# Flamingo block with gated cross attention and a top-2 expert layer: both layer norms folded into the products behind them

## The chip, the cores and the metric

One core of one Trainium2 chip. The metric is the device time in microseconds (us) of one execution, median of several runs. Engines as the profile calls them: PE (TensorE; PEld is its weight loads), DVE (VectorE), ACT (ScalarE), POOL (GpSimd), SP (SyncE, which issues the DMAs).

## What is computed

64 sequences of 256 tokens of width 256, each with a context of 77 rows; 4 heads of 64; 8 experts, of which 2 are used per token, all in f32:

```
x = x + tanh(g_xattn) * xattn(layernorm(x), ctx)
x = x + tanh(g_ffn) * ffn(layernorm(x))

layernorm(x) = (x - mean) / sqrt(var + 1e-5)
xattn: q = rms_norm(x @ Wq, qn_w); k, v = split(ctx @ Wkv); k = rms_norm(k, kn_w)     per head
       softmax(q k^T / 8) v, then @ Wfc + fc_b
ffn:   logits = x @ Wr^T; w = softmax of the top 2; each token goes to its 2 experts (x @ We[e]),
       an expert takes at most 97 tokens of a sequence (later ones dropped); sum of w * expert output
```

## The kernel before

The work is cut into 32 pairs of sequences: 512 tokens in four tiles of 128 rows (x_sb, 128 x 4 x 256). Every f32 operand of a large product is split into a high and a low part (ACT copies the high part out of PSUM, DVE subtracts it to get the low part), and a product is three matmuls for each 128 rows of contraction (`product`, L302). The weights are split once, at the start (`weights_hi` on ACT, `weights_lo` on DVE).

There is no scheduler: each engine's order is written out by hand. A pair goes through three stages, and in each step three pairs are in work at once: f (front: norm, k, v, q, attention), p (the pair before: output projection, residual, second norm, router), and m (the one before that: experts). A step has 16 slots (`slot(k, m, p, f)`), in each of which PE does one expert product of m (`moe`, 6 matmuls of 512 columns) and, between them, the work of p and f. The first two steps (`fill`) have no m, and the first no p. Then come one step, a hardware loop of 14 passes with two steps each, and three last steps.

The parts around the change:
- First norm: DVE's `ln1` (bn_stats, bn_aggr, var + eps, L742), POOL's `ln1` raises to the power -0.5 (rstd1, L408), DVE's `ln1_shift` makes -mean * rstd, ACT's `ln1` writes the normed rows xn1 (four activations, L513), PE's `x_transpose` (L1079) waits for them, and for DVE to have read banks A and B (`x1_done`). Second norm: the same with `residual` (L760), `ln2`, `ln2_shift`, xn2 and `x2_transpose` (L1151).
- Attention: q's squares are summed by PE, `q_mean` on DVE adds eps (q_ve), POOL raises to -0.5 (q_r), DVE's `row_max` makes s_bias, ACT the exps, DVE the inverses p_inv, POOL's `normalise` scales probs, PE transposes them, ACT and DVE split pT (`pT_part`), PE's `attend` takes pT and v.
- Router: DVE's `route(p, 1)` (second choice) ends with the instructions gap, eq, rank, first, mask, both, and stands in DVE's order right before the pT subtractions. `gates` follows them. ACT's `router_exp` takes the exponential of gap.
- POOL: `finish_tile` sums ACT's expert outputs (a_sum) and adds DVE's (y). After `normalise` of the last tile it goes on with `finish_tile(m, 2)`.
- First pair: the parts of We are made on ACT in slots 7 and 8, on DVE in slots 8 and 12.

Of the kernel before, what the change touches and what calls it, by code (L numbers as in the profile page):

```python
# [20 lines left out]
ALU = mybir.AluOpType  # L21
# [3 lines left out]
P = 128  # L25
# [44 lines left out]
def build(nc, x, ctx_in, g_xattn, g_ffn, Wq, Wkv, Wfc, fc_b, qn_w, kn_w, Wr, We, out):  # L70
    es = ExitStack()
    with es:  # L72
# [23 lines left out]
        minus_half = sb("minus_half", [P, 2 * 8])  # L96
        tanh_g = sb("tanh_g", [P, 2])
# [17 lines left out]
        rstd1 = sb("rstd1", [P, T])  # L115
        shift1 = sb("shift1", [P, T])
        xn1 = sb("xn1", [P, T, D])
# [28 lines left out]
        shift2 = sb("shift2", [P, T])  # L146
        xn2 = sb("xn2", [P, T, D])
# [42 lines left out]
        ROUTE_HALF, GAP_STEP, ROUTE_STEPS = 7, 9, 14  # L190
# [7 lines left out]
        setup_v = sem("setup_v")  # L198

# [9 lines left out]
        rstd1_done = sig("rstd1_done", 1)  # L209
        shift1_done = sig("shift1_done", 1)  # L210
        xn1_done = sig("xn1_done", T)
# [42 lines left out]
        shift2_done = sig("shift2_done", 1)  # L254
        xn2_done = sig("xn2_done", T)
# [9 lines left out]
        GATE_STEPS = 8  # L265
# [25 lines left out]
        STAGE0_USERS = 3  # L291

# [40 lines left out]
        def _(sp):  # L333
            def load(pair):

                for used in (xb_done, xn1_done, cT_ps):
                    sp.wait_ge(used.sem, used.before(pair, 2))
                    sp.sem_inc(waits_alone, 1)
# [50 lines left out]
        def _(pool):  # L389
# [3 lines left out]
            pool.memset(minus_half[:], -0.5).then_inc(const_ready, 1)  # L393
            for e in range(E):
                pool.memset(first_weight[:, e:e + 1], float(E - e)).then_inc(const_ready, 1)
            pool.wait_ge(const_ready, 4 + E)
# [60 lines left out]
            def slots(m, p, f):  # L457
                if f:
                    ln1(f)
# [34 lines left out]
        def _(act):  # L494
# [26 lines left out]
            def ln2(p):  # L521
                act.wait_ge(shift2_done.sem, shift2_done.at(p))
                act.wait_ge(x2T_ps.sem, x2T_ps.before(p))
                for t in range(T):
                    nc.scalar.activation(xn2[:, t], x1[:, p.parity, t], ACT.Identity,  # L525
                                         scale=rstd2[:, t:t + 1], bias=shift2[:, t:t + 1]
                                         ).then_inc(xn2_done.sem, 1)
# [83 lines left out]
            def slot(k, m, p, f):  # L611
# [8 lines left out]
                if k == 3:  # L620
                    if f:
                        ln1(f)
                        kv(f, 0)
                    if m:
                        experts(m, k)
                if k == 4:
                    if f:
                        xT_part(f, 0)
                        xT_part(f, 1)
                        kv(f, 1)  # L630
                    if p:
                        ln2(p)
# [46 lines left out]
            def fill():  # L679
                for f, p in ((Pair(0, 0), None), (Pair(0, 1), Pair(0, 0))):  # L680
                    for k in range(SLOTS):
# [5 lines left out]
                        if k in (7, 8) and p is None:  # L687
                            weights_hi([FRONT_WEIGHTS + k - 7])
# [37 lines left out]

# [551 lines left out]
```

## Time and profile before

| | us |
|---|---|
| median of 3 runs | 1505.57 |
| the runs | 1491.66, 1505.6, 1505.57 |
| the profiled execution, its time | 1491.66 |
| its span, first to last instruction | 1489.9 |
| granted PE clock, mean over the span | 0.983 of full |

The rows below are of the profiled execution. Times in a timeline count from the start of the span; a row merges like instructions that follow each other, "x6" is their number, and in brackets stands the time that the engine was idle before, and what released it. PE's matmuls are pipelined, so neighbouring rows overlap.

### The profile page before, as it was taken

Reading aid. Unit: us, or ns where it says so; the run is one execution under the profiler, and the core shown is the slowest. Engines: PE = TensorE matmul, PEld = TensorE weight load, DVE = VectorE, ACT = ScalarE, POOL = GpSimd, SP = SyncE. Lnnn points to the kernel's source line nnn. Section 1 sums busy time; section 2 is a strip of 40 time slices with the busy share of each in tenths; the row PEclk is TensorE's granted clock in tenths of the full one; section 3 lists DMA queues with packets and bytes.
Section 4 is the critical chain, followed back from the end, with each engine's and each line's share of the span. In section 5 each row is a group of like instructions: output and inputs, shape, how many; then the busy total and the mean of one; then the engine's idle time right before and its main releaser. Section 6 shows DMA issues by size and latency. Waiting matters only on the chain. (4 is left out here: it accounts for less than half of the span.)

```text
span 1489.9 us, 30216 instructions
## 1 busy us (share of the span) xinstructions
PE 1428.1 (96%) x8320; PEld 1192.5 (80%) x8320; DVE 1076.6 (72%) x3085; ACT 889.7 (60%) x2536; POOL 766.9 (51%) x915
## 2 busy tenths in 40 slices
PE   5899999999999999999999999999999999999998
PEld 4688887878888887888888878787887878878876
DVE  5667767777777677767777777777776777677764
ACT  6546666656566566566556566565566566566552
POOL 3335455445555445555545555445654554554554
PEclk8689999999999999999999999999999999999999
DMA  4000000000000000000000000000000000000000
GB/s 144 19 1 34 33 25 17 33 26 33 33 15 25 31 28 33 33 12 29 26 33 33 33 7 33 26 33 33 33 7 33 26 33 33 33 8 33 8 21 22
DMA packets 29021, 42.76 MB, mean 29 GB/s; under 512 B 4672, under 2 KB 12288, under 8 KB 28928
## 3 DMA queue, kind: packets, MB, share of 16 engines
q1 hardware_dynamic: 28928, 41.90, 8.2%
q14 instruction: 81, 0.66, 0.1%
q8 instruction: 12, 0.20, 0.1%
HBM read 25.11 MB, written 16.78 MB: 28 GB/s over the span
## 5 line engine op out<-in xcount | busy, mean ns | idle before, releaser
L305 PE MATMUL bkM<-we,x2T 128*128 128x512 f32 x3072 | 789.7, 398 | 1.1 <-DVE acc_v L933 1.1
L305 PEld LDWEIGHTS bkM<-we,x2T 128*128 128x128 f32 x3072 | 555.3, 189 | 111.3 <-DVE acc_v L933 1.8
L606 ACT ACTIVATE a_out<-bkM,gate 128x256 f32<-128x256 f32 x512 | 216.2, 478 | 170.9 <-PE bkM L305 166.5
L450 POOL TENSOR_TENSOR a_sum<-a_sum,a_out 128x256 f32<-128x256 f32 x256 | 190.5, 744 | 112.6 <-ACT a_out L606 93.9
L933 DVE SCALAR_TENSOR_TENSOR acc_v<-bkM,gate,acc_v 128x256 f32<-128x256 f32 x384 | 185.6, 483 | 36.8 <-PE bkM L305 27.0
L406 POOL TENSOR_TENSOR rstd<-ve,minus_half 128x4 f32<-128x4 f32 x64 | 64.9, 1014 | 256.5 <-DVE ve L740 256.5
L406 POOL TENSOR_TENSOR q_r<-q_ve,minus_half 128x16 f32<-128x16 f32 x32 | 93.2, 2912 | 135.0 <-DVE q_ve L816 135.0
L517 ACT ACTIVATE xn<-x_sb,shift,rstd 128x256 f32<-128x256 f32 x128 | 66.6, 592 | 112.0 <-DVE shift L749 112.0
L437 POOL TENSOR_TENSOR probs<-probs,p_inv 128x308 f32<-128x308 f32 x128 | 90.5, 718 | 78.9 <-DVE p_inv L831 78.9
L406 POOL TENSOR_TENSOR k_r<-k_ve,minus_half 77x8 f32<-77x8 f32 x32 | 52.3, 1635 | 121.8 <-DVE k_ve L789 121.8
L455 POOL TENSOR_TENSOR y<-a_sum,acc_v 128x256 f32<-128x256 f32 x128 | 94.0, 734 | 10.9
L450 POOL TENSOR_TENSOR a_sum<-a_out 128x256 f32<-128x256 f32 x128 | 94.3, 737 | 3.9 <-ACT a_out L606 3.9
L416 POOL TENSOR_TENSOR xb<-x_sb,bias_g 128x256 f32<-128x256 f32 x128 | 94.0, 746 | 0.0
L933 DVE SCALAR_TENSOR_TENSOR acc_v<-bkM,gate,x 128x256 f32<-128x256 f32 x128 | 61.8, 483 | 27.8 <-PE bkM L305 22.7
L305 PE MATMUL bkF<-pT,vz 77*128 77x256 f32 x384 | 60.2, 295 | 21.0 <-DVE pT L729 21.0
L566 ACT ACTIVATE probs<-bkA,s_bias,q_r 128x77 f32<-128x77 f32 x128 | 51.5, 414 | 44.0 <-DVE s_bias L826 44.0
L305 PEld LDWEIGHTS bkF<-pT,vz 77*128 77x128 f32 x384 | 53.8, 197 | 25.7 <-issue 23.3
L525 ACT ACTIVATE xn<-x,shift,rstd 128x256 f32<-128x256 f32 x128 | 66.4, 596 | 0.6 <-DVE shift L749 0.6
L1114 PEld LDWEIGHTS bkE<-head_ones,q_sq 128*128 128x128 f32 x512 | 61.9, 191 | 4.0 <-issue 1.5
L1114 PE MATMUL bkE<-head_ones,q_sq 128*128 128x2 f32 x512 | 59.0, 246 | 1.1 <-DVE kn L795 1.1
L305 PEld LDWEIGHTS bkA<-wfc,oT 128*128 128x128 f32 x384 | 50.0, 193 | 9.2 <-DVE oT L729 7.7
L305 PE MATMUL bkD<-wkv,cT 128*77 128x512 f32 x192 | 51.0, 402 | 6.1 <-DVE wkv L720 6.1
(162 smaller groups left out, 2784.8 us busy)
## 6 DMA issues: line engine op xcount, KB each, us to landing
x_sb<-in_x SPq DMA_DIRECT2D x32, 512.0 KB, 3.6
out<-y SPq DMA_DIRECT2D x64, 256.0 KB, 2.0
ctx_sb<-in_ctx SPq DMA_DIRECT2D x32, 154.0 KB
stage<-in_L_ffn_We SPq DMA_DIRECT2D x2, 1024.0 KB, 6.9
stage<-in_L_xattn_Wkv SPq DMA_DIRECT2D x1, 512.0 KB, 6.3
stage<-in_L_xattn_Wq SPq DMA_DIRECT2D x1, 256.0 KB, 6.5
stage<-in_L_xattn_Wfc SPq DMA_DIRECT2D x1, 256.0 KB, 4.4
bias_bc<-in_L_xattn_fc_b SPq DMA_DIRECT2D x1, 128.0 KB, 5.4
```

Source lines behind the costliest of these rows:

```text
L305: mm = nc.tensor.matmul(out, l, r, start=(i == 0), stop=(i == len(terms) - 1))
L406: return nc.gpsimd.tensor_tensor(dst, src, minus_half[0:parts, 0:n], ALU.pow)
L416: nc.gpsimd.tensor_tensor(xb[:, t], x_sb[:, f.parity, t], bias_g[:], ALU.add).then_inc(xb_done.sem, 1)
L437: nc.gpsimd.tensor_tensor(pr, pr, p_inv[:, t].unsqueeze(2).to_broadcast([P, H, LK]), ALU.mult).then_inc(probs_done.sem, 1)
L450: nc.gpsimd.tensor_tensor(a, o[:, 0] if i == 1 else a, o[:, i], ALU.add).then_inc(a_summed.sem, 1)
L455: nc.gpsimd.tensor_tensor(y[:, t], a, acc_v[:, t], ALU.add).then_inc(y_done[t].sem, 1)
L517: nc.scalar.activation(xn1[:, t], x_sb[:, f.parity, t], ACT.Identity, scale=rstd1[:, t:t + 1], bias=shift1[:, t:t + 1]).then_inc(xn1_done. ...
L525: nc.scalar.activation(xn2[:, t], x1[:, p.parity, t], ACT.Identity, scale=rstd2[:, t:t + 1], bias=shift2[:, t:t + 1]).then_inc(xn2_done.se ...
L566: ins = nc.scalar.activation(probs[:, t, h * LK:(h + 1) * LK], s_bank[t][:, h * LK:(h + 1) * LK], ACT.Exp, scale=q_r[:, t, h:h + 1], bias= ...
L606: ins = nc.scalar.activation(a_out[:, t % 2, (e // 4) * 2 + i], bkM[1][:, i * D:(i + 1) * D], ACT.Copy, scale=gate[:, m.parity, t, e:e + 1])
L933: nc.vector.scalar_tensor_tensor(out=acc_v[:, t], in0=bkM[0][:, i * D:(i + 1) * D], scalar=gate[:, m.parity, t, e:e + 1], in1=src, op0=ALU ...
L1114: mm = pe.matmul(ssq_ps[:, c0:c0 + 2], q_sq[:, m, t * P:(t + 1) * P], head_ones[:], start=True, stop=True)
```

## The change

The mean of a row goes out of a product if the mean over the contraction is taken off each column of the weights first: Wq, Wr and We are centred once, in place, in the staging tile. PE multiplies them with a matrix of 1/256 (full f32), DVE subtracts the result. So the raw rows are transposed. The scale of the first norm cancels in q's rms norm except for its epsilon: q_ve becomes ssq/64 + eps * (var + eps). The scale of the second is put on the gap of the two best logits (ahead of the exponential) and on the gates; the choice of experts doesn't need it. Both shifts, both xn tiles, POOL's first power and their semaphores go. The centring of Wq and Wr stands in the first pair before the k/v product, that of We in slots 13 and 14, and both parts of We are now made there.

```diff
@@ gpsimd
-            def ln1(f):
-                pool.wait_ge(var1_done.sem, var1_done.at(f))
-                pool.wait_ge(xn1_done.sem, xn1_done.before(f))
-                pow_m_half(rstd1[:], ve1[:], T, P).then_inc(rstd1_done.sem, 1)
...
             def ln2(p):
                 pool.wait_ge(var2_done.sem, var2_done.at(p))
-                pool.wait_ge(xn2_done.sem, xn2_done.before(p))
+                pool.wait_ge(gate_chain.sem, gate_chain.before(p))
@@ scalar
+                    if n in (WQ, WR, WE):
+                        act.wait_ge(centred, {WQ: CENTRED_WQ, WR: CENTRED_WR, WE: CENTRED_WE}[n])
...
-            def ln1(f):
-                act.wait_ge(shift1_done.sem, shift1_done.at(f))
-                act.wait_ge(xT_ps.sem, xT_ps.before(f))
-                for t in range(T):
-                    nc.scalar.activation(xn1[:, t], x_sb[:, f.parity, t], ACT.Identity,
-                                         scale=rstd1[:, t:t + 1], bias=shift1[:, t:t + 1]
-                                         ).then_inc(xn1_done.sem, 1)
...
-                        if k in (7, 8) and p is None:
-                            weights_hi([FRONT_WEIGHTS + k - 7])
+                        if k == 13 and p is None:
+                            weights_hi(range(FRONT_WEIGHTS, len(weights)))
@@ vector
+            def centre_front():
+                for n, (ps, w) in ((WQ, (bkM[0][:, 0:D], stage[:, 0, 0:KC * D])),
+                                   (WR, (bkM[1][:, 0:E], stage_r[:].rearrange("p k e -> p (k e)")))):
+                    dve.wait_ge(mean_ps, CENTRED_WQ if n == WQ else CENTRED_WR)
+                    width = ps.shape[-1]
+                    nc.vector.tensor_tensor(chunked(w, width), chunked(w, width),
+                                            ps.unsqueeze(1).to_broadcast([P, KC, width]), ALU.subtract
+                                            ).then_inc(centred, 1)
+            def centre_experts():
+                for c in range(WE_CHUNKS):
+                    dve.wait_ge(mean_ps, CENTRED_WR + c + 1)
+                    cols = slice(c * 512, (c + 1) * 512)
+                    for k in range(KC):
+                        nc.vector.tensor_tensor(stage[:, 1 - k, cols], stage[:, 1 - k, cols], bkM[c % 2][:],
+                                                ALU.subtract).then_inc(centred, 1)
...
-                nc.vector.tensor_scalar(q_ve[:], ssq_ps, 1.0 / DH, EPS, ALU.mult, ALU.add
-                                        ).then_inc(q_ve_done.sem, 1)
+                dve.wait_ge(var1_done.sem, var1_done.at(f))
+                nc.vector.scalar_tensor_tensor(
+                    out=q_ve[:].rearrange("p (t h) -> p t h", h=H), in0=ssq_ps.rearrange("p (t h) -> p t h", h=H),
+                    scalar=1.0 / DH, in1=ve1[:].unsqueeze(2).to_broadcast([P, T, H]), op0=ALU.mult, op1=ALU.add
+                ).then_inc(q_ve_done.sem, 1)
...
                 if i == 1:
                     did(nc.vector.tensor_tensor(gap[:], top[:, 1], top[:, 0], ALU.subtract))
+                    after()
+                    dve.wait_ge(rstd2_done.sem, rstd2_done.at(p))
+                    did(nc.vector.tensor_tensor(gap[:], gap[:], rstd2[:], ALU.mult))
                     assert steps[0] == GAP_STEP
...
                 did(nc.vector.reciprocal(w_top[:, 0], den[:]))
                 dve.wait_ge(gate_chain.sem, gate_chain.at(p, 2))
+                did(nc.vector.tensor_tensor(w_top[:, 0], w_top[:, 0], rstd2[:], ALU.mult))
+                dve.wait_ge(gate_chain.sem, gate_chain.at(p, 3))
...
+                            centre_front()
                             weights_lo(range(UNGATED))
...
-                        if k in (8, 12) and p is None:
-                            weights_lo([FRONT_WEIGHTS + (k == 12)])
+                        if k == 13 and p is None:
+                            centre_experts()
+                            weights_lo(range(FRONT_WEIGHTS, len(weights)))
@@ tensor
+            def mean(out, parts):
+                for i, w in enumerate(parts):
+                    mm = pe.matmul(out, row_mean[:], w, start=(i == 0), stop=(i == len(parts) - 1))
+                mm.then_inc(mean_ps, 1)
+            def mean_experts():
+                for k in range(KC):
+                    pe.wait_ge(stage_in[WE + k], 16)
+                for c in range(WE_CHUNKS):
+                    pe.wait_ge(centred, CENTRED_WR + (max(c - 1, 0)) * KC)
+                    mean(bkM[c % 2][:], [stage[:, 1 - k, c * 512:(c + 1) * 512] for k in range(KC)])
...
             def x_transpose(f):
-                pe.wait_ge(xn1_done.sem, xn1_done.at(f))
+                pe.wait_ge(x_in[f.parity], 16 * f.half + 16)
                 pe.wait_ge(x1_done.sem, x1_done.before(f))
...
             def x2_transpose(p, k):
-                pe.wait_ge(xn2_done.sem, xn2_done.at(p))
+                pe.wait_ge(x1_done.sem, x1_done.at(p))
                 pe.wait_ge(o_lo.sem, o_lo.at(p))
...
+                        if k == 1 and p is None:
+                            mean_front()
+                        if k == 14 and p is None:
+                            mean_experts()
```

Where instructions move. DVE, second half of the routing of a pair in a loop step, before (the parts of mask added up are `both`, pT is the transposed probabilities):

```order
L831 RECIPROCAL p_inv<-p_sum 128x4 [waits exp_done]
L871 TENSOR_REDUCE top<-lg 128x4 [waits top2]
L874 TENSOR_TENSOR gap<-top 128x4 [waits top2]
L876 TENSOR_TENSOR eq<-lg,top 128x32
L878 TENSOR_TENSOR rank<-eq,first_weight 128x32 [waits top2]
L880 TENSOR_REDUCE first<-rank 128x4 [waits top2]
L882 TENSOR_TENSOR mask<-rank,first 128x32 [waits top2]
```

And after:

```order
L815 RECIPROCAL p_inv<-p_sum 128x4 [waits exp_done]
L855 TENSOR_REDUCE top<-lg 128x4 [waits top2]
L858 TENSOR_TENSOR gap<-top 128x4 [waits top2]
L861 TENSOR_TENSOR gap<-gap,rstd 128x4 [waits rstd2_done,top2]
L863 TENSOR_TENSOR eq<-lg,top 128x32
L865 TENSOR_TENSOR rank<-eq,first_weight 128x32 [waits top2]
L867 TENSOR_REDUCE first<-rank 128x4 [waits top2]
L869 TENSOR_TENSOR mask<-rank,first 128x32 [waits top2]
```

One multiplication of gap by rstd, with a wait for gap ahead of it, stands between gap and eq; the rest keeps its order.

DVE, from the inverses to the last low part of pT in the first pair, before:

```order
L831 RECIPROCAL p_inv<-p_sum 128x4 [waits exp_done] x4
L723 SCALAR_TENSOR_TENSOR we<-stage,tanh_g,we 128x2048 [waits hi_ready]
L729 TENSOR_TENSOR pT<-bkA,pT 77x4x128 [waits pT_hi]
L729 TENSOR_TENSOR pT<-bkB,pT 77x4x128 [waits pT_hi]
L729 TENSOR_TENSOR pT<-bkD,pT 77x4x128 [waits pT_hi]
L729 TENSOR_TENSOR pT<-bkE,pT 77x4x128 [waits pT_hi]
```

And after:

```order
L815 RECIPROCAL p_inv<-p_sum 128x4 [waits exp_done] x4
L720 TENSOR_TENSOR pT<-bkA,pT 77x4x128 [waits pT_hi]
L720 TENSOR_TENSOR pT<-bkB,pT 77x4x128 [waits pT_hi]
L715 TENSOR_TENSOR stage<-stage,bkM 128x512 [waits mean_ps]
L715 TENSOR_TENSOR stage<-stage,bkM 128x512
...
L695 SCALAR_TENSOR_TENSOR we<-stage,tanh_g,we 128x2048 [waits hi_ready] x2
L720 TENSOR_TENSOR pT<-bkD,pT 77x4x128 [waits pT_hi]
L720 TENSOR_TENSOR pT<-bkE,pT 77x4x128 [waits pT_hi]
```

Eight subtractions (the two rows with stage stand four times) and both low parts of We, the first of which stood ahead of the row maxima, now lie between the second and the third low part of pT.

PE, the start of the first pair, after (before, the first wkv row followed the ctx rows):

```order
L1060 MATMUL bkE<-ident,ctx_sb 128x77 x3
L1066 MATMUL bkM<-stage,row_mean 128x256 [waits stage_in1]
L1066 MATMUL bkM<-stage,row_mean 128x256
L1066 MATMUL bkM<-stage_r,row_mean 128x8 [waits stage_in3]
L1066 MATMUL bkM<-stage_r,row_mean 128x8
L301 MATMUL bkD<-wkv,cT 77x512 [waits cT_lo,setup_v,stage_used]
```

The means of Wq and Wr, which wait for the loads of these weights, stand ahead of the first k/v product.

## Rows read from the trace of the kernel before

**Rows 1.** The page, busy us of each engine (share of the span) xinstructions.

```profile
PE 1428.1 (96%) x8320; PEld 1192.5 (80%) x8320; DVE 1076.6 (72%) x3085; ACT 889.7 (60%) x2536; POOL 766.9 (51%) x915
```

**Rows 2.** Waits of the whole span: engine, line, waited for: us in total, times, longest.

```profile
ACT probs L566 <- DVE s_bias L826: 44.0, 32, 2.0
...
PE bkF L305 <- DVE pT L729: 21.0, 32, 0.7
...
PE bkA L1084 <- ACT xn L517: 10.9, 15, 0.9
```

**Rows 3.** Timeline of PE, 700 to 795: start, us, what.

```profile
700.55 4.40 PE L305 MATMUL bkM<-we,x2T 128*128 128x512 f32 x18
...
744.89 4.40 PE L305 MATMUL bkM<-we,x2T 128*128 128x512 f32 x18
...
753.20 0.94 PE L305 MATMUL bkF<-pT,vz 77*128 77x256 f32 x6 [0.68 <-DVE pT L729]
...
768.77 0.65 PE L1084 MATMUL bkA<-ident,xn 128*128 128x128 f32 x4 [0.92 <-ACT xn L517]
...
790.53 4.41 PE L305 MATMUL bkM<-we,x2T 128*128 128x512 f32 x18
```

**Rows 4.** Timeline of DVE, end of the routing of the same pair.

```profile
749.42 0.66 DVE L874 TENSOR_TENSOR gap<-top 128x4 f32<-128x4 f32 x1
750.00 0.18 DVE L876 TENSOR_TENSOR eq<-lg,top 128x32 f32<-128x32 f32 x1
750.21 0.60 DVE L878 TENSOR_TENSOR rank<-eq,first_weight 128x32 f32<-128x32 f32 x1
...
751.07 0.56 DVE L882 TENSOR_TENSOR mask<-rank,first 128x32 f32<-128x32 f32 x1
751.67 0.19 DVE L888 TENSOR_TENSOR both<-mask 128x32 bf16<-128x32 f32 x1
...
752.38 0.68 DVE L729 TENSOR_TENSOR pT<-bkB,pT 77x512 fp32r<-77x512 f32 x1
```

**Rows 5.** Timeline of POOL, the same stretch.

```profile
749.36 0.70 POOL L437 TENSOR_TENSOR probs<-probs,p_inv 128x308 f32<-128x308 f32 x1 [0.26 <-DVE p_inv L831]
750.02 0.75 POOL L450 TENSOR_TENSOR a_sum<-a_out 128x256 f32<-128x256 f32 x1
750.85 1.61 POOL L450 TENSOR_TENSOR a_sum<-a_sum,a_out 128x256 f32<-128x256 f32 x2
752.54 0.72 POOL L455 TENSOR_TENSOR y<-a_sum,acc_v 128x256 f32<-128x256 f32 x1
```

**Rows 6.** Timeline of DVE, the loop turn behind it.

```profile
759.89 0.69 DVE L729 TENSOR_TENSOR oT<-bkC,oT 128x512 fp32r<-128x512 f32 x1 [2.29 <-issue]
...
766.48 0.69 DVE L767 TENSOR_TENSOR x<-bkB,xb 128x512 f32<-128x512 f32 x1
```

**Rows 7.** Timelines of PE, ACT and DVE in the first two pairs.

```profile
10.66 2.85 PE L305 MATMUL bkD<-wkv,cT 128*77 128x512 f32 x6 [6.13 <-DVE wkv L720]
...
33.76 1.14 PE L1132 MATMUL bkA<-ident,probs 128*77 128x128 f32 x4 [1.63 <-POOL probs L437]
...
41.96 1.62 PE L305 MATMUL bkF<-pT,vz 77*128 77x256 f32 x6 [0.22 <-DVE pT L729]
...
12.19 0.22 ACT L506 ACTIVATE wr<-stage_r 128x16 fp32r<-128x16 f32 x1
...
26.09 2.01 ACT L508 ACTIVATE we<-stage,tanh_g 128x2048 fp32r<-128x2048 f32 x1
...
9.38 1.22 DVE L720 TENSOR_TENSOR wkv<-stage,wkv 128x1024 fp32r<-128x1024 f32 x1 [0.87 <-ACT wkv L506]
...
36.39 2.32 DVE L723 SCALAR_TENSOR_TENSOR we<-stage,tanh_g,we 128x2048 fp32r<-128x2048 f32 x1
...
56.08 0.16 DVE L749 SCALAR_TENSOR_TENSOR shift<-mv,rstd 128x4 f32<-128x4 f32 x1 [1.12 <-POOL rstd L406]
```

**Rows 8.** Busy by stretch, 36 to 40 us; behind POOL the granted PE clock.

```profile
36.00:40.00 4.00, 1.53 (x7) 1.15 (x7) 3.70 (x5) 1.68 (x5) 2.72 (x1) 0.50 0.00 0
```

More of the change, by code:

```diff
@@ L334, in load @@
             def load(pair):
-                for used in (xb_done, xn1_done, cT_ps):
+                for used in (xb_done, xT_ps, cT_ps):
                     sp.wait_ge(used.sem, used.before(pair, 2))
@@ L625, in slot @@
                         experts(m, k)
[L626 to L632, printed above, removed]
+                if k == 4 and f:
+                    xT_part(f, 0)
+                    xT_part(f, 1)
+                    kv(f, 1)
                 if k == 5 and m:
@@ L725, in weights_lo, with layernorm_stats @@
                                                        op1=ALU.subtract).then_inc(stage_used, 1)
+            def centre_front():
[13 more added lines that the diff above has]
+                                                ALU.subtract).then_inc(centred, 1)
             def lo(dst, src, hi):
                 return nc.vector.tensor_tensor(dst, src, hi.bitcast(F32), ALU.subtract)
-            def layernorm_stats(pair, src, stats, mv, ve, stats_done, var_done, tiles):
+            def layernorm_stats(pair, src, stats, mv, ve, stats_done, var_done, tiles, unit=1.0):
                 for t in tiles:
@@ L739, in layernorm_stats @@
                     dve.wait_ge(var_done.sem, var_done.at(pair, T))
-                    nc.vector.tensor_scalar(ve[:], mv[:, :, 1], EPS, None, ALU.add).then_inc(var_done.sem, 1)
+                    if unit == 1.0:
+                        nc.vector.tensor_scalar(ve[:], mv[:, :, 1], EPS, None, ALU.add).then_inc(var_done.sem, 1)
+                    else:
+                        nc.vector.tensor_scalar(ve[:], mv[:, :, 1], EPS, unit, ALU.add, ALU.mult
+                                                ).then_inc(var_done.sem, 1)
             def ln1(f):
                 dve.wait_ge(x_in[f.parity], 16 * f.half + 16)
-                dve.wait_ge(xn1_done.sem, xn1_done.before(f))
-                layernorm_stats(f, x_sb[:, f.parity], stats1, mv1, ve1, stats1_done, var1_done, range(T))
-            def shift(mv, rstd, dst):
-                return nc.vector.scalar_tensor_tensor(out=dst, in0=mv[:, :, 0], scalar=-1.0, in1=rstd[:],
-                                                      op0=ALU.mult, op1=ALU.mult)
-            def ln1_shift(f):
-                dve.wait_ge(rstd1_done.sem, rstd1_done.at(f))
-                shift(mv1, rstd1, shift1[:]).then_inc(shift1_done.sem, 1)
-            def ln2_shift(p):
-                dve.wait_ge(rstd2_done.sem, rstd2_done.at(p))
-                shift(mv2, rstd2, shift2[:]).then_inc(shift2_done.sem, 1)
+                layernorm_stats(f, x_sb[:, f.parity], stats1, mv1, ve1, stats1_done, var1_done, range(T), EPS)
             def residual(p, i):
@@ L763, in residual @@
                 if i == 0:
-                    dve.wait_ge(xn2_done.sem, xn2_done.before(p))
+                    dve.wait_ge(rstd2_done.sem, rstd2_done.before(p))
                 dve.wait_ge(v_added.sem, v_added.before(p, 2))
@@ L956, in slot @@
                         experts(m, k)
-                if k == 3:
-                    if p:
-                        ln2_shift(p)
-                    if f:
-                        kv(f, 0)
+                if k == 3 and f:
+                    kv(f, 0)
                 if k == 4:
@@ L1077, in ctx_transpose, with mean_front @@
                 tr.then_inc(cT_ps.sem, 1)
+            def mean(out, parts):
+                for i, w in enumerate(parts):
+                    mm = pe.matmul(out, row_mean[:], w, start=(i == 0), stop=(i == len(parts) - 1))
+                mm.then_inc(mean_ps, 1)
+            def mean_front():
+                pe.wait_ge(stage_in[WQ], 16)
+                mean(bkM[0][:, 0:D], [stage[:, 0, k * D:(k + 1) * D] for k in range(KC)])
+                pe.wait_ge(stage_in[WR], 16 * KC)
+                mean(bkM[1][:, 0:E], [stage_r[:, k] for k in range(KC)])
+            def mean_experts():
[4 more added lines that the diff above has]
+                    mean(bkM[c % 2][:], [stage[:, 1 - k, c * 512:(c + 1) * 512] for k in range(KC)])
             def x_transpose(f):
-                pe.wait_ge(xn1_done.sem, xn1_done.at(f))
+                pe.wait_ge(x_in[f.parity], 16 * f.half + 16)
                 pe.wait_ge(x1_done.sem, x1_done.before(f))
```

48 lines of the change are left out of this document (16 added, 32 removed).

## The prediction

> **What bounds the kernel now.** I read the page's busy shares first. PE is busy 96% of the span, no other engine above 72% [rows 1]. So time taken off VectorE (DVE), ScalarE (ACT) or GpSimd (POOL) is worth only what it takes off a wait of PE. Next the list of waits, for PE alone: apart from the first microseconds it waits at two places, 32 times for pT, about 0.66 us each, and 15 times for xn [rows 2]. Then PE's own timeline over three pairs, from one expert product to the same one of the next pair: 744.89 - 700.55 = 44.34 us for a pair without the wait for xn, 790.53 - 744.89 = 45.64 us for one with it [rows 3]. The second kind comes at every turn of the hardware loop (13 turns back, two pairs in each pass): DVE stands still 2.29 us with nothing to wait for before its first subtraction of the pass [rows 6], the chain stats, rstd, shift, xn comes late, and PE idles 0.92 us at the transposes of xn. The wait for pT is in every pair, 0.68 us.
>
> Then DVE and POOL around that wait. The last microseconds before it are one chain on DVE: gap, eq, rank, first, mask, both, then two subtractions pT, after whose second PE starts (752.38 + 0.68 = 753.06, PE at 753.20) [rows 3, 4]. Three small instructions of it are long: gap 0.66, rank 0.60, mask 0.56, while eq and both of like size take 0.18 and 0.19. Laid beside POOL's timeline, each long one ends where a POOL instruction ends: gap at 750.08 (POOL's probs 750.06), rank at 750.81 (a_sum 750.77), mask at 751.63 (the first of the pair of a_sums that starts at 750.85 and runs 1.61) [rows 4, 5]. DVE instructions with two operands in SBUF stand until POOL's running one is through, and POOL's sequence here is back to back. The chain moves in steps of one POOL instruction, about 0.84 us from end to end.
>
> **The change, part by part.**
>
> 1. *The xn chain goes.* PE transposes the raw rows, and waits for the loaded block and for the residual sum of the pair before, which reads the same banks. At a loop turn that sum ends at 766.48 + 0.69 = 767.17 [rows 6], PE wanted its transposes at 768.77 - 0.92 = 767.85 [rows 3]: no new wait, 0.7 us to spare. DVE's standstill stays, as the loop does, with a small wait of PE at the output projection. So of 1.30 us per turn I take 1.15: 13 x 1.15 = **-15 us**. Ends: 0 (another DVE result late in its place) and 13 x 1.30 = -17.
>
> 2. *ACT loses 8 activations per pair, POOL one power.* Worth nothing by itself: PE doesn't wait for them elsewhere. The exps that lead to pT start when DVE's s_bias comes (32 waits, 44.0 us in all [rows 2]), which hangs on POOL's power q_r behind PE's q squares, and none of these moves. q_ve becomes a two-operand form, but with one operand in PSUM: 0.
>
> 3. *One multiplication more in route, between gap and eq.* It reads gap and rstd, both in SBUF, and waits for gap. Gap ends at 750.08; the new one can't start before about 750.12, when POOL's a_sum (from 750.02) is running, so it ends near 750.8. eq follows at once, as it does now behind gap. rank then meets the second a_sum, mask the third, and both starts about 752.6 where it starts at 751.67 now: one POOL step later, 0.85 us, for an instruction that would take 0.16 to 0.2 alone. PE stands behind it with everything queued (attention, experts, the next pair), so it is paid in full in each of the 30 pairs in which routing, attention and expert sums run together: 30 x 0.85 = **+25.5 us**. Ends: 30 x 0.2 = 6 if it slips in between, 30 x 1.65 = 50 if both meets a POOL instruction too. I take the middle, since all three long rows of now follow the rule. ACT's exp of the gap waits 0.15 us longer, with its expert activation and two pT copies behind; they have over 0.5 us until DVE needs them: 0.
>
> 4. *One multiplication more in the gates*, about 0.2 us, after pT, where POOL rests: the gates are done 0.5 us before PE's second attention bank needs them. 0 in the loop, and with 3 about **+1 us** in the last pairs, where PE waits for both.
>
> 5. *The centring, once, in the first pair.* Ahead: PE's column means of Wq and Wr stand before the first k/v product. Wr has landed by 12.19 [rows 7]; mean 0.3, subtraction 0.2, then DVE's low part of Wkv 1.2, which is now queued behind both: k/v at 13.9 instead of 10.66 [rows 7], +3.3. Given back: POOL's last normalise of that pair took 2.72 us beside DVE's 128x2048 low part (36.39) and takes 0.70 otherwise [rows 5, 7, 8], since that low part moves away: -2.0. So the last transposes of probs of that pair end about 1.3 us later, near 41.8 (now 1.5 us before the second half of attention starts, 41.96 [rows 7]).
> Behind them, all in a row before the second half of attention: PE's 8 products of 512 columns; two last subtractions of 512 columns on DVE, 1.3; ACT's two high parts, which now wait for all of it, 2 x 2.0 = 4.0; DVE's second low part 2.3 (the first lies beside ACT); then DVE's pT 3 and 4, queued behind, 1.3 [rows 4, 7]. No row shows a product in full f32 of 512 columns. Bounds: like the split products, 4.40 / 18 = 0.24 us each [rows 3], 2.0 in all; or by column like the f32 transposes at the half clock of that stretch (granted 0.50 [rows 8], which is 1.2 GHz), 1.14 for 4 x 128 columns, 9.1 in all [rows 7]. I take 9.1, which has the same type and clock. 41.8 + 9.1 + 1.3 + 4.0 + 2.3 + 1.3 = 59.8 against 41.96 now: +17.8. In the second pair DVE no longer waits 1.12 us for rstd ahead of xT [rows 7], and the waits of PE for xn outside the loop turns go, another 1 us: -2. The fill together **+16 us**, from +8 to +22.
> The Trainium skill (page FP8 and Floating Point Precision, TensorE Precision Notes) says that true FP32 goes through the array in four passes. By it the eight would take 4 x 0.24 x 8 = 7.8 us at full clock and 15.6 at half, an estimate: the sum would be from 1 us lower to 6 us higher.
>
> **Sum**: -15 + 25.5 + 1 + 16 = +27.5 us. On the profiled execution (span 1489.9, its time 1491.66): 1519.2. Two of the three runs of before lie 13.9 us above it, at 1505.6, and agree within 0.03; nothing in the trace says why. With the whole offset it is 1533.1. If the offset were a longer standstill at the loop turns, the 0.7 us to spare would take up a part of it. I predict 1531, on the level of the median (+1.7%).
>
> **Rivals.**
> - *A. As summed*: the added multiplication costs a POOL step. For: three rows that end with POOL's instructions, the same in every pair I compared. Against: it rests on 0.1 us of timing. 0.66.
> - *B. It slips in.* If it starts in the gap between two POOL instructions, as eq and both do, it costs 0.2 and the rest is cancelled by the loop turns: -15 + 6 + 1 + 16 = +8: 1513. 0.18. Not slower by what can be told.
> - *C. The lighter ACT and POOL shorten the wait for pT too*, and the fill costs only its lower end. 30 x 0.68 = -20, -15, +8: -27, so 1478. For: ACT loses 4 us per pair. Against: those lie in the first half of the pair, and the exps wait for s_bias [rows 2]. 0.05.
> - *D. Two POOL steps*: mask or both also meets POOL's y [rows 5]. 1531 + 24 = 1555, decided by whether DVE's both starts before POOL's y, which start within 0.1 us of each other. 0.11.
>
> **How the numbers follow.** About 1% (15 us) is what a measurement of this kernel can tell from no change. A is slower by more than that in most of its range (1519 to 1545, by the fill and the offset), B in few cases, D always, C is faster. Slower 0.68, same 0.26, faster 0.06. The range reaches from B's lower half to D's near end: 1506 to 1553.
>
> **What would show it.** Right: PE has no wait for the transposes of the raw rows at the loop turns; PE's wait for pT is 1.5 us instead of 0.68; the new multiplication lasts 0.6 to 0.7, and DVE's both starts 0.85 us later against PE's position; the second half of the first pair's attention starts at about 60 instead of 41.96; a pair takes 45.2 us, turn or not. Wrong: the new one lasts under 0.3 and a pair 44.6; or PE waits at the transposes for the residual sum; or the eight products take 2 us, or 15; or the pT wait shrinks.

## The result, and the profile after

The changed kernel takes 1538.9 us (median of 12 runs), the kernel before 1498.4 beside it; the ratio is 1.026, interval 1.022 to 1.031: slower. Seven of the 12 runs lie at 1536.2 to 1539.0 with a granted clock of 0.982 to 0.985, five at 1561.2 to 1572.4 with one of 0.963 to 0.972, and the profiled execution is one of the five (1572.4, 0.965), so I read from it stretches at full clock and no difference of whole spans. Of the 12 runs of before six took 1489.4 to 1492.4 and six 1504.5 to 1507.2. Against the 1491.66 of the execution that the prediction worked on the change costs some 47 us, against the slower six some 33; all sums below are against the first, since the trace and before's runs in the first four experiments (1491.7) are of that kind.

The page of the changed kernel answers to [rows 1]: DVE 10 instructions more, ACT 256 less, POOL 31 less.

```profile
PE 1476.7 (94%) x8344; PEld 1219.7 (78%) x8344; DVE 1101.6 (70%) x3095; ACT 769.5 (49%) x2280; POOL 727.7 (46%) x884
```

PE's waits over the whole span answer to [rows 2] (what waits, for what: us in total, times, longest):

```profile
PE bkF L301 <- DVE pT L720: 40.5, 32, 8.7
PE bkC L1185 <- DVE both L875: 16.3, 24, 0.8
PE bkD L301 <- DVE cT L720: 7.4, 13, 0.6
```

The wait for xn is gone and none came for the raw rows. The wait for pT is 1.03 instead of 0.66 us (the longest, 8.7, is in the first pair). PE now waits in 24 pairs for `both`, with which its next products give each token its position at its expert, and 13 times, once in a loop turn, for cT.

The first reading is the pair at 748, without a loop turn and at full clock, DVE then POOL [rows 4, 5]:

```profile
748.12 0.65 DVE L858 TENSOR_TENSOR gap<-top 128x4 f32<-128x4 f32 x1
748.81 0.65 DVE L861 TENSOR_TENSOR gap<-gap,rstd 128x4 f32<-128x4 f32 x1
...
749.60 0.70 DVE L865 TENSOR_TENSOR rank<-eq,first_weight 128x32 f32<-128x32 f32 x1
...
750.56 0.56 DVE L869 TENSOR_TENSOR mask<-rank,first 128x32 f32<-128x32 f32 x1
751.15 0.19 DVE L875 TENSOR_TENSOR both<-mask 128x32 bf16<-128x32 f32 x1
```

```profile
748.72 0.72 POOL L442 TENSOR_TENSOR a_sum<-a_out 128x256 f32<-128x256 f32 x1
749.52 1.55 POOL L442 TENSOR_TENSOR a_sum<-a_sum,a_out 128x256 f32<-128x256 f32 x2
751.14 0.78 POOL L447 TENSOR_TENSOR y<-a_sum,acc_v 128x256 f32<-128x256 f32 x1
```

The new multiplication lasts 0.65 and ends at 749.46, where the first a_sum ends (749.44). `both` starts 3.03 us behind gap, where it was 2.25 [rows 4]: one POOL step, the length of one POOL instruction. Measured from one start of the transposed probabilities to the next, such pairs take 45.20 to 45.21 (before 44.33). Here `both` gets in first and POOL's y, which starts within 0.01 us of it, lasts 0.78. In the pair at 700 the same two start within 0.01 us again, y has its usual 0.72, and `both` is held:

```profile
703.73 0.77 DVE L875 TENSOR_TENSOR both<-mask 128x32 bf16<-128x32 f32 x1
```

```profile
703.72 0.72 POOL L447 TENSOR_TENSOR y<-a_sum,acc_v 128x256 f32<-128x256 f32 x1
```

Pairs of that kind take 45.78 where they hold no loop turn. The race of y and `both` goes one way or the other from pair to pair.

Of the 0.87 us only 0.66 lie between the transposed probabilities and the attention (4.07 us before, 4.73 now). Part of the rest is in PE's expert products, which all last a little longer; a row of 18, at full clock, answers to the 4.40 of [rows 3]:

```profile
743.63 4.48 PE L301 MATMUL bkM<-we,x2T 128*128 128x512 f32 x18
```

The second reading is the loop turn [rows 6]: DVE, then PE.

```profile
712.60 0.69 DVE L720 TENSOR_TENSOR oT<-bkC,oT 128x512 fp32r<-128x512 f32 x1 [2.33 <-issue]
715.67 0.48 DVE L922 SCALAR_TENSOR_TENSOR acc_v<-bkM,gate,x 128x256 f32<-128x256 f32 x1 [2.38 <-issue]
```

```profile
716.73 1.67 PE L301 MATMUL bkM<-we,x2T 128*128 128x512 f32 x6 [0.29 <-DVE acc_v L922]
718.98 1.62 PE L301 MATMUL bkD<-wkv,cT 128*77 128x512 f32 x6 [0.59 <-DVE cT L720]
```

"issue" means that DVE waited for nothing that the profile shows. Before there was one such standstill of 2.29 us at the turn and a second of some 0.8, at the statistics of the first norm:

```profile
762.74 1.08 DVE L733 BATCH_NORM_STATS2 stats<-x_sb 128x6 f32<-128x256 f32 x3 [0.91 <-issue]
```

Now the first still lasts 2.3, and the second, which has moved forward to an expert sum, 2.4 at most and 2.1 on average. PE waits at cT, and in some turns at the experts, instead of at xn. The shortest turn pair takes 46.87 (before 45.65): 1.66 above a pair without a turn, where it was 1.32.

The third is the fill: PE, then ACT [rows 7].

```profile
14.48 2.84 PE L301 MATMUL bkD<-wkv,cT 128*77 128x512 f32 x6 [1.40 <-DVE wkv L692]
...
38.80 0.86 PE L1137 MATMUL bkE<-ident,probs 128*77 128x128 f32 x4
39.49 7.03 PE L1066 MATMUL bkM<-stage,row_mean 128*128 128x512 f32 x16
45.96 1.27 PE L301 MATMUL bkF<-pT,vz 77*128 77x256 f32 x6
55.93 1.62 PE L301 MATMUL bkF<-pT,vz 77*128 77x256 f32 x6 [8.71 <-DVE pT L720]
...
96.06 2.76 PE L301 MATMUL bkM<-we,x2T 128*128 128x512 f32 x6
```

```profile
47.94 3.89 ACT L500 ACTIVATE we<-stage,tanh_g 128x2048 fp32r<-128x2048 f32 x2 [7.66 <-DVE stage L715]
```

The busy shares from 40 to 46 us, with the granted clock behind POOL's:

```profile
40.00:46.00 6.00, 6.00 (x17) 2.63 (x15) 3.73 (x6) 0.28 (x1) 0.00 (x0) 1.00 0.00 0
```

The eight mean products take 7.03 us, stand as 16 instructions and run at full clock; the second half of the attention starts at 55.93, 14.0 later than before, and the first expert product at 96.06 (before 83.07): the fill costs 13 us here. In the other traces with the centring that product starts at 97.3 to 98.6, so 13 is the lower end of 13 to 15.

### The profile page after: what moved, and what is told of

Same layout as the page of the kernel before. It is cut to its first block and busy times, and to the rows that moved or that the text cites. A ratio compares the mean times of both kernels' runs of the same rounds, so it can differ in the third digit from the quotient of the medians.

```text
span 1570.6 us, 29993 instructions
## 1 busy us (share of the span) xinstructions
PE 1476.7 (94%) x8344; PEld 1219.7 (78%) x8344; DVE 1101.6 (70%) x3095; ACT 769.5 (49%) x2280; POOL 727.7 (46%) x884
## 5 line engine op out<-in xcount | busy, mean ns | idle before, releaser
L301 PE MATMUL bkM<-we,x2T 128*128 128x512 f32 x3072 | 818.5, 409 | 2.6 <-DVE acc_v L922 2.5
L301 PEld LDWEIGHTS bkM<-we,x2T 128*128 128x128 f32 x3072 | 567.6, 193 | 123.2 <-DVE acc_v L922 3.5
L403 POOL TENSOR_TENSOR rstd<-ve,minus_half 128x4 f32<-128x4 f32 x32 | 32.6, 1018 | 322.4 <-DVE ve L732 322.4
L301 PE MATMUL bkF<-pT,vz 77*128 77x256 f32 x384 | 69.6, 327 | 40.5 <-DVE pT L720 40.5
L301 PEld LDWEIGHTS bkF<-pT,vz 77*128 77x128 f32 x384 | 64.0, 230 | 47.5 <-issue 43.2
L518 ACT ACTIVATE k_sq<-bkD 77x256 f32<-77x256 f32 x32 | 12.2, 380 | 168.7 <-PE bkD L301 168.7
L720 DVE TENSOR_TENSOR oT<-bkC,oT 128x512 fp32r<-128x512 f32 x32 | 22.1, 692 | 45.8 <-issue 30.5
```

What stands on the lines that cost most here:

```text
L301: mm = nc.tensor.matmul(out, l, r, start=(i == 0), stop=(i == len(terms) - 1))
L403: return nc.gpsimd.tensor_tensor(dst, src, minus_half[0:parts, 0:n], ALU.pow)
L518: nc.scalar.activation(k_sq[:, b], kv_bank[b][0:LK, 0:D], ACT.Square).then_inc(k_sq_done.sem, 1)
L720: return nc.vector.tensor_tensor(dst, src, hi.bitcast(F32), ALU.subtract)
```

## The experiments

Pair periods below are from one start of the transposed probabilities to the next; before has 44.33, and 45.65 at a turn. All ratios are against the kernel before on the same chip.

**e1, the changed kernel again.**

> The changed kernel unchanged, for a profile with an undisturbed PE clock. Theory (POOL steps in the routing, fill, loop turn): a pair inside the loop body takes 45.2 us, the one over the turn 46.5 to 47.4, the first expert product starts 13 us later than before, time about 1537, mean granted clock 0.984. Rival (the PE clock falls in the longer wait for pT and that makes most of the loss): pairs of 47.3 us with a stretch at half clock also in this profile.

1567.9 us at a clock of 0.967, not the 1537 at 0.984 that the theory had; pairs of 47.3 with a stretch at half clock, the rival's sign, are there again. The kinds of pair are the same (45.2, 45.78, 47.35; turns from 46.7), and the first expert product starts at 97.6. It adds only that the kinds are no accident of one profile.

**e2, the multiplication out of the chain**: gap is scaled after DVE's second pT part, and ACT's exponential follows its last pT copy.

```diff
-                    after()
-                    dve.wait_ge(rstd2_done.sem, rstd2_done.at(p))
-                    did(nc.vector.tensor_tensor(gap[:], gap[:], rstd2[:], ALU.mult))
...
                         pT_part(f, 1)
+                    if p:
+                        gap_scale(p)
...
                         pT_part(f, 3)
+                    if p:
+                        router_exp(p)
```

> The changed kernel with the multiplication of gap moved behind the second pT part, and the exponential on ACT behind the last pT copy. Theory (the multiplication in the chain costs one POOL step, in the pairs where the last instruction is hit too 1.5 us): both starts as early as in the kernel before, PE waits 0.7 us for pT, and 30 x 0.85 to 1.2 = 25 to 35 us come back: 1504 to 1513. Rival (the loss is in the loop turn and the fill): under 10 us come back.

1516.0, ratio 1.016 [1.014, 1.018]. Pairs of 44.54, turns of 46.05, PE's wait for pT back at 0.53, none for `both`. The time lies above the 1504 to 1513 that was expected. So the place of this one instruction costs 22.9 us (1538.9 - 1516.0, from two series), a little under the 25 to 35 of the theory. What is left over before, 24.3, is fill (first expert product at 97.8, +14.7), 0.21 in each of 29 pairs (+6), and the turns (46.05 - 44.54 = 1.51 against 1.32, +2.5).

**e3, only the multiplication**: the kernel before, with gap multiplied by a tile of ones at the same place.

```diff
                     did(nc.vector.tensor_tensor(gap[:], top[:, 1], top[:, 0], ALU.subtract))
+                    after()
+                    did(nc.vector.tensor_tensor(gap[:], gap[:], ones[:], ALU.mult))
```

> The kernel before with one more multiplication, gap by a tile of ones, at the same place in the routing; its value leaves the output as it is. Theory: the one instruction of 4 columns costs 25 to 35 us, so 1.7 to 2.3% over the kernel before, its own length 0.65, both 0.85 us later. Rival (it costs its own length, and the change's loss has other sources): 0.2 us x 30 = 6 us, 0.4%.

1539.7, ratio 1.032 [1.031, 1.034], at a clock of 0.963 to 0.974. One instruction on four numbers a partition costs 48 us, where 25 to 35 was expected. The pairs are 45.09 and 45.7, one POOL step (0.76) and `both` held too, and 46.7 and 47.25, which the sum didn't have. Not all of the 48 is the chain's: the instruction also stands in the loop's body and ahead of it, the second standstill is longer here too (up to 1.7 us, in 9 turns), and the shortest turn pair, 47.10, lies 2.0 above one without a turn.

**e4, the change without its centring.** It leaves out the subtraction of the column means, so the means stay in the results; the parts of We are made in slots 7, 8 and 12 as before.

```diff
-                            centre_front()
...
-                            centre_experts()
...
-                            mean_front()
...
-                            mean_experts()
```

> The changed kernel without the centring of the weights (no column means, no subtractions, so the means of the rows stay in the products), and the parts of We made in slots 7, 8 and 12 again. Theory: the fill is as short as before or 1 to 2 us shorter, first expert product at 82 us, and 13 us come back against the changed kernel: 1525. Rival (the fill's loss is hidden or given back later): under 4 us.

1503.2, ratio 1.009 [1.007, 1.011]. The first expert product starts at 79.7, so the centring costs 16.4 us of fill and the rest of the change saves 3.4 there. Pairs of 45.21: the POOL step, without `both` held. And at the turns 45.5: DVE stands still once (2.36) and the second standstill isn't there. A turn costs 0.3 us more than a pair without one, 1.0 less than before, of the 1.15 that were predicted; but the second standstill went with it, so this alone doesn't show that the folded norm is what gave it. The theory had expected 1525 and 13 us back against the changed kernel; 35.7 came back. The centring thus costs more than its own work: its ten subtractions stand ahead of the loop in DVE's program, and may move the loop's instructions in it.

That is what the next three test, with memsets of a column that nothing reads, ahead of the loop on DVE.

```diff
                         if k == 2 and p is None:
+                            for i in range(32):
+                                dve.memset(filler[:, i:i + 1], 0.0)
```

**e6, before with 32 of them:**

> The kernel before with the same 32 memsets. Theory: the pair over the turn takes 44.3 us instead of 45.6, 13 x 1.3 = 17 us less: 1475, 1.1% faster than before. Rival: no difference.

**e7, before with 9** (the changed kernel has 9 more DVE instructions ahead of its loop):

> The kernel before with 9 such memsets, as many instructions as the change puts ahead of the loop on DVE. Theory: DVE's second standstill moves from the stats to an instruction earlier in the body and grows from 0.8 to about 2 us, as in the changed kernel; the pair over the turn takes 1 us or more longer, 13 to 20 us in all: 1505 to 1512. Rival: no difference.

**e5, the changed kernel with 32:**

> The changed kernel with 32 one-column memsets of an unused tile on DVE, once, in slot 2 of the first pair, ahead of the loop. Theory (DVE's two standstills at the loop turn, 2.4 and 2.1 us, come from where the loop body lies in DVE's instruction stream): both go, a pair over the turn takes 45.2 to 45.8 us like the other, 13 x 1.5 to 2.2 = 20 to 29 us come back, 1510 to 1520. Rival (they come from the jump itself or from the loads of the pair): no difference within 5 us, or 1 us more for the memsets. The Trainium skill (page Advanced Engine Details and Errata, ISA Cache) says that an engine's instruction cache has two lines of 256 instructions; by it a body of some 290 instructions that starts near the end of a line touches three, and 32 more ahead of it make that two.

e6 took 1475.9 us, ratio 0.990 [0.989, 0.991]: every pair, turn or not, takes 44.3, DVE has no standstill, and PE no wait for xn. e7 took 1512.3, ratio 1.014 [1.013, 1.016]: standstills of 2.39 and 2.32 on average, turns of 47.15. Both came as expected. DVE in a turn of e7, and what PE waits for:

```profile
769.12 0.69 DVE L730 TENSOR_TENSOR oT<-bkC,oT 128x512 fp32r<-128x512 f32 x1 [2.32 <-issue]
772.28 0.48 DVE L934 SCALAR_TENSOR_TENSOR acc_v<-bkM,gate,x 128x256 f32<-128x256 f32 x1 [2.47 <-issue]
```

```profile
PE bkA L1087 <- ACT xn L518: 13.9, 15, 1.0
PE bkD L306 <- DVE cT L730: 7.7, 13, 0.6
```

The same kernel with instructions that do nothing is 16 us faster or 21 slower. So the second standstill is a matter of place. (The memsets' tile also shifts the addresses of tiles behind it, which was not tried by itself.) And the wait for xn that the change was to remove exists, in the loop, only behind DVE's standstill.

These rows also give the comparison that e4 doesn't: e7 has the two standstills at the places where the changed kernel has them, and the unfolded norm. A turn costs it 47.15 - 44.32 = 2.83 us above a pair without one, the changed kernel 1.66 and e2 1.51, and most of the difference is the wait for xn, 0.9 to 1.0 each time. With standstills alike the folded norm gives 1.2 to 1.3 us per turn, and the shift of the body takes 2.83 - 1.32 = 1.5 per turn, 20 us in 13 turns. The Trainium skill (page Advanced Engine Details and Errata, ISA Cache) says that an engine's instruction cache has two lines of 256 instructions each. By that rule a loop body that is longer than one line lies in two lines or touches three, by where it begins. The traces show 192 DVE instructions in a pass of the loop; with the waits that the program has beside them I put the body at some 290, an estimate. e6 and e7 agree in kind (no standstill, or two of 2.3 us); no row here shows a cache.

e5 lost its standstills too, as the theory said, but took 1565.1, ratio 1.050 [1.047, 1.052], where 1510 to 1520 was expected: a miss. Most pairs take 47.3. PE's timeline and the busy shares by stretch (busy us of PE, PEld, DVE, ACT, POOL, then the granted clock) in one of them:

```profile
745.02 0.18 PE L1188 MATMUL bkC<-both,before 128*128 128x16 bf16 x1 [0.71 <-DVE both L876]
...
746.31 0.94 PE L302 MATMUL bkF<-pT,vz 77*128 77x256 f32 x6 [1.03 <-DVE pT L721]
```

```profile
742.00:745.00 3.00, 2.32 (x15) 1.70 (x13) 2.86 (x7) 2.60 (x7) 2.77 (x5) 1.00 0.00 0
745.00:748.00 3.00, 1.95 (x14) 1.74 (x15) 2.90 (x9) 0.00 (x0) 0.60 (x1) 0.97 0.00 0
748.00:751.00 3.00, 3.00 (x13) 2.72 (x13) 1.67 (x8) 1.29 (x3) 0.73 (x1) 0.50 0.00 0
751.00:754.00 3.00, 3.00 (x21) 2.67 (x21) 1.45 (x3) 0.74 (x2) 1.47 (x2) 0.96 0.10 37
```

PE idles 0.71 and 1.03 us, and behind the two waits the granted clock is 0.50 for three microseconds, that is 1.2 instead of 2.4 GHz, which costs 47.3 - 45.8 = 1.5 us. That is the third price of the multiplication. But the waits alone don't decide it. The next pair has the same two, keeps its clock at 1.00 and takes 45.76:

```profile
792.38 0.18 PE L1188 MATMUL bkC<-both,before 128*128 128x16 bf16 x1 [0.71 <-DVE both L876]
...
793.66 0.95 PE L302 MATMUL bkF<-pT,vz 77*128 77x256 f32 x6 [1.03 <-DVE pT L721]
```

```profile
796.00:799.00 3.00, 3.00 (x24) 2.81 (x23) 2.15 (x6) 1.92 (x4) 1.80 (x3) 1.00 0.00 0
```

That the multiplication brings the falls is shown by the kernels with and without it in its place (e5 beside e8, e10 beside e6); that it does so by these waits is argued from where the falls stand.

**e8, e2 with 32 memsets**, so neither the chain nor the standstills:

> The changed kernel with the multiplication of gap behind the second pT part and the 32 memsets. Theory (the three causes add up): every pair 44.55 us, only the fill's 14 us and 30 x 0.2 = 6 us remain, less the 17 us of the turns: 1491.7 + 14 + 6 - 17 = 1495. Rival (the causes overlap): over 1503.

1497.5, ratio 1.004 [1.003, 1.005], near the 1495 expected; all pairs 44.53, clock 0.982 to 0.984. Beside e5, only the place of the multiplication and of ACT's exponential differs: 67.6 us. Beside e6 it is 21.6 slower: 15 of fill (first expert product at 98.5 and 83.3), 29 x 0.21 = 6 in the pairs, though PE's wait for pT is shorter (0.54 against 0.68), and 1 behind the last pair. The groups by line tell where; e6, then e8 (count | busy us, mean ns | idle before):

```profile
L306 PE MATMUL bkM<-we,x2T 128*128 128x512 f32 x3072 | 789.3, 398 | 1.4 <-DVE acc_v L934 1.4
```

```profile
L303 PE MATMUL bkM<-we,x2T 128*128 128x512 f32 x3072 | 799.4, 401 | 1.7 <-DVE acc_v L926 1.7
```

The same 3072 expert matmuls take 10 us more, at the same granted clock (1.00 from 1000 to 1200 us in both); less the 30 x 0.14 = 4 of the shorter wait, that is the 6. e4, uncentred, has 799.5, and e11, below, on the kernel before, 788.8, so it is neither the centring nor the multiplication. What in the folding does it (the raw rows as data, or the addresses, which shift as both xn tiles go) was not tried.

**e10, e6 with the multiplication by ones**, to see whether the clock falls without the changed kernel's other parts; **e9, the same with a constant**, one operand in SBUF, to test the prediction's rule on two operands.

```diff
+                    did(nc.vector.tensor_scalar(gap[:], gap[:], 1.0, None, ALU.mult))
```

> The same with the multiplication by a tile of ones (two SBUF operands), all else equal. Theory (the POOL step, and a clock that falls where both is blocked too, whatever the norms do): pairs of 45.1, 45.7 and 47.3 mixed, no standstill at the turns, granted clock under 0.97, 1530 to 1560. Rival (the clock falls only with the changed kernel's other features: raw rows transposed, fill with centring): pairs of 45.1 and 45.7 at a clock of 0.98, 1499 to 1510.

> The kernel before with the 32 memsets ahead of the loop, and one instruction more in route between gap and eq: a multiplication of gap by the constant 1.0, so with one operand in SBUF. Theory (an instruction with two SBUF operands stands until POOL's running one is through, one with a single SBUF operand doesn't): the new one lasts 0.1 to 0.2, rank still ends with the first a_sum, mask with the second, and nothing is later: pairs of 44.3 to 44.5, about 1476 to 1482. Rival (any instruction more in this chain costs a POOL step, because the ones behind it meet POOL later): pairs of 45.1, 1475.9 + 30 x 0.77 = 1499, or more where the clock falls.

e10 took 1550.0, ratio 1.029 [1.026, 1.033] (before stood at 1505.7 on this chip), clock 0.951 to 0.959, pairs of 45.1, 45.7, 46.7, 47.3, 48.3 and 48.8, no standstill: the theory in time and clock, while pairs of 46.7 and over 48 were not in it. e9 missed: 1531.2 to 1563.3 beside 1502.2 to 1508.2, at clocks of 0.946 to 0.963, where 1476 to 1482 was expected; pairs of 45.11, 46.7 and 48.3. Its DVE and POOL rows:

```profile
720.54 0.66 DVE L877 TENSOR_SCALAR gap<-gap 128x4 f32<-128x4 f32 x1
...
722.07 0.19 DVE L883 TENSOR_REDUCE first<-rank 128x4 f32<-128x32 f32 x1
```

```profile
720.44 0.72 POOL L451 TENSOR_TENSOR a_sum<-a_out 128x256 f32<-128x256 f32 x1
```

The form with one operand in SBUF is held as well, 0.66 us until POOL's a_sum ends, so my rule on two operands was too narrow. The Trainium skill (page SBUF — State Buffer, Who interferes with whom) says that DVE and GpSimd share one pair of ports by an exclusive lock, that two SBUF inputs contend for it, that tensor_scalar can too, in a mode that uses both ports, and tensor_reduce on this chip never. The rows agree: 0.66 here, and 0.19 for every tensor_reduce. Also in e9 the clock falls behind waits of 0.29 (`both`) and 1.03 us (pT), and not in e4, with 1.03 and mostly no wait for `both`.

**e11 and e12, POOL's sums held back**: POOL waits for `both` ahead of its third `finish_tile`; the rest as in e6 and e5.

```diff
                 if m:
+                    if p:
+                        pool.wait_ge(top2.sem, top2.at(p))
                     finish_tile(m, 2)
```

> The changed kernel with the 32 memsets and the same wait of POOL for both. Theory: with no POOL instruction beside the chain the multiplication costs 0.2 or nothing, PE waits for neither both nor (by more than 0.3 us) pT, so that the clock has no long idle to fall behind: pairs of 43.7 to 44.0, granted clock 0.98, the fill as before (first expert product at 98): 1497.5 - 30 x 0.6 = 1480, against 1565 without the wait. Rival (the fall of the clock belongs to the changed kernel whatever the chain does): clock under 0.97 and over 1500.

> The kernel before with the 32 memsets, and POOL waits for both of the same step ahead of its third finish_tile (three a_sum and y), so that no POOL instruction runs beside the routing's second half behind probs. Theory (the long rows of that chain are DVE waiting for POOL's running instruction): rank and mask take 0.2 instead of 0.60 and 0.56, both ends 0.7 earlier, PE's wait for pT (0.68) goes, pairs of 43.7 to 43.8, 1475.9 - 30 x 0.6 = 1458. Rival (the moved sums block the gates instead, or ACT's outputs come late, and PE waits there): pairs of 44.3 or more, 1476 to 1500. If the durations are the instructions' own, rank and mask stay at 0.6 and nothing changes.

e12 took 1502.9, ratio 1.006 [1.004, 1.007], where e5 took 1565.1; clock 0.984, all pairs 44.73. Its DVE rows beside those at 748 above:

```profile
717.97 0.17 DVE L864 TENSOR_TENSOR gap<-gap,rstd 128x4 f32<-128x4 f32 x1
...
718.27 0.19 DVE L868 TENSOR_TENSOR rank<-eq,first_weight 128x32 f32<-128x32 f32 x1
...
718.71 0.19 DVE L872 TENSOR_TENSOR mask<-rank,first 128x32 f32<-128x32 f32 x1
...
721.98 0.56 DVE L894 TENSOR_TENSOR w_top<-w_top,rstd 128x4 f32<-128x4 f32 x1
```

```profile
724.12 1.65 PE L302 MATMUL bkC<-pT,vz 77*128 77x256 f32 x12 [0.60 <-DVE gate L907]
```

The same multiplication takes 0.17 with POOL at rest, and rank and mask 0.19 instead of 0.70 and 0.56; PE waits neither for `both` nor for pT. But POOL's sums now run beside the gates, which they hold (0.56), and PE waits 0.60 for those: the theory on the cause held, the further gain of 0.6 us per pair, for which 1480 was expected, did not come. e11 likewise: 1473.1 where 1458 was expected, ratio 0.986 [0.984, 0.987], pairs of 44.25, a wait of 0.44 for the gates in place of 0.68 for pT. Its median is 2.8 us below that of e6, which ran on another chip, where before was 2.6 us faster than here. It and e6 are faster than both kernels of the change, by 1% to 1.4% against before.

## Why the prediction was right, and where it was wrong

The time predicted was 1531, the range 1506 to 1553, slower 0.68; measured 1538.9. The sum of the forecast, +27.5, was 20 us short of the +47, and one step of it failed outright.

- **The failed step is "DVE's standstill stays, as the loop does, with a small wait of PE at the output projection", so -15.** The turns gave no gain: the second standstill grew from 0.8 to 2.1 us on average, PE waits at cT (0.57 us in each of 13 turns) and not at the output projection, and a turn costs 0.34 more than before on top of the POOL step, +4 in 13 turns instead of -15: most of the 20. The gain itself was there (e7 beside the changed kernel and e2: 1.2 to 1.3 us per turn), but its condition wasn't checked: the change puts nine more DVE instructions ahead of the loop, and e7 shows that nine that do nothing cost 1.5 per turn. The prediction's own worse end, 0, didn't reach that far.
- **The multiplication, +25.5, had the right mechanism and place, and a sum that is right by chance.** It is 0.65 long and a pair takes 45.2, as said. But of the 0.87 us per pair only 0.66 is its own, 20 us in all; the other 0.21 comes from the rest of the change, the slower expert matmuls above all, and is in no step of mine: I took durations of unchanged instructions as unchanged. Rival D, with `both` held by y, came true in part of the pairs, for 0.58 and not 0.8 more. In the runs at a clock of 0.983 the other terms leave about 47 - 13 - 25 - 4 = 5 us for these, 8 or 9 pairs, where PE waits for `both` in 24 pairs of each of the two profiled executions at 0.965 and 0.967; no trace of a run at 0.983 exists, so that division is worked out and not shown. PE's wait for pT was predicted at 1.5 and is 1.03: the positions' products, between, now start late themselves. The rule behind it, on two operands in SBUF, was too narrow (e9).
- **The clock** was in no term. In the two profiles of the changed kernel, in e3, e5, e9 and e10 it falls to half behind the longer waits. What decides whether a pair or an execution has this wasn't found: the granted clock of the changed kernel is 0.982 or more in 7 of 12 runs, and that of e5 0.963 or less in all 6.
- **The fill, +16, was +13** to 15 (range 8 to 22): k/v at 14.5 instead of 13.9, the last transposes of probs done at 39.7 instead of 41.8, the products 7.0 instead of 9.1, and so attention at 55.9 instead of 59.8; ACT's and DVE's shares behind them came as summed, within 0.4. The prediction took the half clock for the products, and it was full from 40 us on, after PE had been busy 2.98 of the 3 us before 39. The rule of four passes in the Trainium skill (page FP8 and Floating Point Precision, TensorE Precision Notes) gave the estimates of 7.8 at full clock and 15.6 at half; the rows, at full clock, show 7.03, 10% under the first.
- **The multiplication in the gates, +1**: it lasts 0.16. From the start of the last pair's transposed probabilities to the end of the span e8 takes 67.6 us and e6 66.7, which fits, but this isn't separated from the slower expert matmuls.
- **ACT and POOL made lighter: 0**, as said; with 256 activations less no wait of PE in the loop shrank by more than the slower expert matmuls take up (e8 beside e6), so rival C did not come.
- **The offset of 13.9 us**: six of before's 12 runs have it, and so has the series at 1505.7 (the others are at 1491.7, 1491.5 and 1494.1); it stays unexplained. The seven runs of the changed kernel at full clock lie within 2.8 us of each other and show no such step. So the sum gave 1519.2 and the offset put the forecast near 1538.9: that it came so close, and inside the range, is in good part luck.

## What to carry to other kernels

Look at what the neighbour engine runs beside a chain of small instructions before adding one: here one multiplication of 0.17 us cost 0.66 in each pair, and with `both` held and the clock at half up to 3.0 (47.3 against 44.3). Ask of every edit ahead of a hardware loop where it moves the loop's body in each engine's program, compare turns only between kernels whose standstills are alike, and try a few instructions that do nothing: 32 of them gave 15.7 us, as much as was forecast for the whole removed chain. A wait that stands only behind a standstill is no term of its own; remove the cause first, then see what the rest is worth.

## What the runs showed of the hardware

- The same DVE loop body has standstills of 2.4 and 2.3 us per turn (e7), of 2.4 and 0.8 (before), or none (e6), by the number of instructions ahead of it. Turn pairs go from 44.3 to 47.15 us with it. The changed body has two (2.3 and 2.1), one (e4) or none (e5).
- DVE instructions of 0.17 to 0.19 us on SBUF operands lasted 0.56 to 0.77 in the routing and the gates where a POOL instruction was running as they started, also with one operand (e9), and 0.17 to 0.19 at the same place where POOL rested (e12); tensor_reduce keeps its 0.19, and subtractions that read PSUM their 0.68.
- PE's granted clock fell from 1.00 to 0.50 behind waits of 0.71 and 1.03 us in a pair of 45 us that was busy otherwise, and was back at 0.96 three microseconds later; in the next pair the same waits left it at 1.00 (e5). In e9 it fell behind 0.29 and 1.03.
- Eight products of 128x512 in full f32 took 7.03 us at a granted clock of 1.00, and stand as 16 instructions (after).
- The same 3072 matmuls on 128x512 took 789 or 799 us in all at the same granted clock, by the kernel they stand in; why is open.
